# Expert tiles filled by the first 8 batches in front, their loads released by those batches' sends

## The chip, the cores and the metric

The kernel runs on one core of one Trainium2 chip. The metric is the device time of one execution in microseconds; lower is better.

## What is computed

Audio of 16 batches is cut into 939 overlapping frames each and turned into 128 coefficients a frame (a windowed cosine transform). One layer follows: an attention whose scores are weighted by a decay instead of a softmax, then a feed-forward part with a shared expert and 8 routed experts, of which each frame uses 2.

```python
h = tok(x)                                    # (16, 939, 128)
h = h + attn(layernorm(h))
xt = layernorm(h).reshape(-1, 128)
shared = silu(xt @ sw1) * (xt @ sw3) @ sw2
scores = xt @ gate_w.T
idx = top_k(scores + biases, 2); p = sigmoid(top_k(scores, 2)); p = p / sum(p)
y_e = (silu(xt @ w1[e]) * (xt @ w3[e])) @ w2[e]     # for the 2 chosen experts of a row
out = h + shared + sum over the 2 chosen of p_e * y_e
```

## The kernel before

It has two halves. In the first a loop over the 16 batches, pipelined in stages, computes transform, attention, shared expert and routing, and GpSimd sends each routed row (with its weight and its destination) to the region of its expert in a DRAM tensor `routed`: 16 indirect DMAs of 120 rows per batch (L451). Rows of a batch stand behind those of the batches before it in each region.

In the second half the experts' rows are worked off in tiles of 256 rows, called slots; there are 125 of them (`SLOTS`). For slot t SP loads a tile of `routed` into one of 8 buffers (`RING`, L389), TensorE transposes it (L1331), ScalarE copies the transposes (L662), TensorE makes the two up-projections (L1088 to L1090), ScalarE applies SiLU (L669), VectorE multiplies (L1046), TensorE makes the down-projection (L1353), VectorE weights the rows into one of 4 buffers (`YS`, L1057), and GpSimd scatters them to a DRAM tensor `results` by two indirect DMAs (L491). `slot_step` of each engine handles three slots at once: iteration `it` loads or transposes slot it, up-projects slot it - 1, down-projects slot it - 2. A load into a buffer waits until the results of the slot 8 earlier have been sent. From slot 72 on the results of finished batches are loaded back by SP (L398, L400), added to the residual by VectorE and stored.

`slot_steps` drives all engines: slots 0 to 7 written out, a counted loop over turns of 8 slots up to slot 71, slots 72 to 79 written out with load-backs, another counted loop, and a tail.

Which rows a slot holds is decided by tables that VectorE computes between the halves (L984 to L1032), from the number of rows that each expert got. Slots are ordered in groups: the tiles that the first 8 batches fill or begin come first (`CUTS` = 8), then those up to batch 12, 14, 15 and 16, so that batches can be finished in that order. For each group VectorE makes an entry for each slot that may belong to it, by comparing and reducing over up to 17 ends of regions (L1011 to L1030). `table_ready` rises to 1 after the first group and to 2 after the last; VectorE's own slot loop stands behind the table.

Before the first load SP issues 8 fillers, tiles of null rows that end each expert's region (L366, after 7 others long before), and then waits in this order:

```python
            for u in range(2):
                sp.wait_ge(rows_sent[u], 16 * TOP * TILES * B // 2)
            sp.wait_ge(filler_sent, 16 * (SPARE + E))
            sp.wait_ge(table_ready, 1)
```

At slot 7 SP and TensorE also wait for `table_ready` 2. GpSimd's queue holds the row sends of all batches and then the result sends, in order.

Of the kernel before, what the change touches and what calls it, by code (L numbers as in the profile page):

```python
# [8 lines left out]
BF16 = mybir.dt.bfloat16  # L9
# [7 lines left out]
B = 16  # L17
# [3 lines left out]
L = 120  # L21
# [19 lines left out]
def slots_most(batches):  # L41

    return (TOP * batches * FRAMES + E * (R - 1)) // R


def slots_least(batches):

    return -(-TOP * batches * FRAMES // R)


CUTS = (8, 12, 14, 15, B)
GROUPS = len(CUTS)
MASKED = sum(c <= B - 4 for c in CUTS)
SLOTS = slots_most(B)
SPARE = SLOTS - -(-TOP * B * FRAMES // R)
# [3 lines left out]
YS = 4  # L59
BACK_TURN = -(-(slots_most(CUTS[0]) - 2) // RING) + 1  # L60
TURNS = SLOTS // RING
ADDED = 2 * (TURNS - BACK_TURN)
ENDS = GROUPS * (E + 1) - 1
LEAD = 4
# [15 lines left out]
def audio_tower(nc, x_t, tok_ident, coefs_t, small, exp_bits, masks, route, tiles, sw13, sw2, w13, w2,  # L80
                routed, results, out):
    with ExitStack() as ctx:
        def sb(name, shape, dt=F32):
            return ctx.enter_context(nc.sbuf_tensor(name, shape, dt))
# [65 lines left out]
        assigned = sb("assigned", [L, TILES, E], BF16)  # L150
        assigned_sum = sb("assigned_sum", [L, E])
        taken = sb("taken", [L, E], BF16)
        taken_cut = sb("taken_cut", [L, GROUPS - 1, E], BF16)
        place = sb("place", [L, TILES, E])
        chosen_place = sb("chosen_place", [L, TILES * TOP, E])
        place_sum = sb("place_sum", [L, TILES * TOP])
# [4 lines left out]
        share_sum = sb("share_sum", [L, TILES])  # L161
        filler = sb("filler", [P, SUB, ROW])
        fill_row = sb("fill_row", [1, E], I32)
        row_weight = sb("row_weight", [1, ENDS])
        count_i = sb("count_i", [1, GROUPS, E], I32)
        tiles_i = sb("tiles_i", [1, GROUPS, E], I32)
        tiles_upto = sb("tiles_upto", [1, (GROUPS + 1) * (E + 1)])
        tiles_f = sb("tiles_f", [1, ENDS])
        region_move = sb("region_move", [1, ENDS])
        group_weight = sb("group_weight", [1, GROUPS - 1])  # L170
        group_base = sb("group_base", [1, GROUPS - 1])
        ones_e = sb("ones_e", [1, ENDS])
# [24 lines left out]
        hid_e = [buf[:, 0:HC * R].rearrange("p (c r) -> p c r", c=HC) for buf in (q_dec[1], xn_t[0])]  # L197

        (mv1, mv2), (ve1, ve2), (rstd1, rstd2) = ([buf[:, n * TILES:(n + 1) * TILES] for n in range(2)] for buf in (mv, ve, rstd))
        high, low = split[:, :, 0:C], split[:, :, C:2 * C]  # L200

        stage_w13 = resid[:, B - 4:B, :].rearrange("p b n -> p (b n)")
# [2 lines left out]
        ranges = []  # L205
        for g in range(GROUPS):
            first = max(g - 1, 0)
            a = LEAD + slots_least(CUTS[g - 1]) if g else 0
            b = LEAD + slots_least(CUTS[g]) if g < GROUPS - 1 else TABLE
            assert first == 0 or slots_most(CUTS[first - 1]) <= a - LEAD  # L210
            ranges.append((a, b, first, first * (E + 1), g * (E + 1) + E))
        slot_past, slot_sum = ([bufs[g % 2][0:1].rearrange("p a b -> p (a b)")[:, 0:(b - a) * (hi - lo)].rearrange("p (t e) -> p t e", e=hi - lo)
                                for g, (a, b, _, lo, hi) in enumerate(ranges)] for bufs in (xn, xn_dec))
# [91 lines left out]
                return t, (n - lag) % RING, turn + (n - lag) // RING  # L305
            return [slot(lag) for lag in range(3)]

        def slot_steps(eng, step, add_early=None):


            for it in range(RING):
                step(it, 0, it)
            with eng.Fori(1, BACK_TURN) as i:
                for n in range(RING):
                    step(i * RING + n, i, n)
            for n in range(RING):
                step(BACK_TURN * RING + n, BACK_TURN, n)
                if add_early:
                    add_early(0, 0, n)
            with eng.Fori(1, TURNS - BACK_TURN) as i:  # L320
                for n in range(RING):
                    step(i * RING + (BACK_TURN * RING + n), i + BACK_TURN, n)
                    if add_early:
                        add_early(i * 2, i, n)
            for it in range(TURNS * RING, SLOTS + 2):
                step(it, it // RING, it % RING)
# [16 lines left out]
        def _(sp):  # L343
# [22 lines left out]
                    sp.dma_start(routed[bass.ds(row, R), :].rearrange("(j p) w -> p j w", p=P),  # L366
                                 filler[:]).then_inc(filler_sent, 16)
            for u in range(2):
                sp.wait_ge(rows_sent[u], 16 * TOP * TILES * B // 2)
            sp.wait_ge(filler_sent, 16 * (SPARE + E))  # L370
            sp.wait_ge(table_ready, 1)

            at_row = []

            def slot_step(it, turn, n):
                s1 = slots(it, turn, n)[0]
                if s1:
                    t, v, used = s1

                    if isinstance(t, int) and t == RING - 1:  # L380
                        sp.wait_ge(table_ready, 2)

                    if n % 4 == 0:
                        at_row[:] = table_entries(mybir.EngineType.SP, slot_row, t + LEAD, 4, ROWS - R)
                    row = at_row[n % 4]

                    if positive(used):
                        sp.wait_ge(y_sent[v], 16 * SUB * used)
                    sp.dma_start(xg[v], routed[bass.ds(row, R), :].rearrange("(j p) w -> p j w", p=P)).then_inc(xg_loaded[v], 16)  # L389
# [13 lines left out]
            def add_early(b, turn, n):  # L403
# [8 lines left out]

                if n in (3, 7) and not isinstance(b, int):
                    store(sp, b + (n // 4 - 2))
            slot_steps(sp, slot_step, add_early)


            for b in range(ADDED, B):
# [258 lines left out]
        def _(dve):  # L677
# [61 lines left out]
            def step(it, pair, u):  # L739
# [235 lines left out]
                if isinstance(it, int) and 1 <= it < SPLITS:  # L975
                    if it == 1:
# [4 lines left out]


            dve.wait_ge(count_psum, 1)
            nc.vector.tensor_tensor(fill_row[:], P_O[0:1, (GROUPS - 1) * E:GROUPS * E], fill_base_s, ALU.add).then_inc(fill_row_ready, 1)  # L984

            nc.vector.memset(tiles_upto[:], 0.0).then_inc(table_step, 1)
            nc.vector.tensor_scalar(count_i[:], P_O[0:1, 0:GROUPS * E].rearrange("p (g e) -> p g e", g=GROUPS), R - 1.0, None, ALU.add).then_inc(table_step, 1)
            dve.wait_ge(table_step, 2)
            nc.vector.tensor_scalar(tiles_i[:], count_i[:], R.bit_length() - 1, None, ALU.logical_shift_right).then_inc(table_step, 1)
            dve.wait_ge(table_step, 3)  # L990
# [1 line left out]
            dve.wait_ge(table_step, 4)  # L992


            nc.vector.tensor_tensor(tiles_f[:], tiles_upto[:, E + 1:E + 1 + ENDS], tiles_upto[:, 0:ENDS], ALU.subtract).then_inc(table_step, 1)
            nc.vector.tensor_tensor(region_move[:], tiles_upto[:, 1:ENDS + 1], tiles_upto[:, E + 1:E + 1 + ENDS], ALU.subtract).then_inc(table_step, 1)
            dve.wait_ge(table_step, 6)
            nc.vector.tensor_tensor_scan(tiles_end[:], ones_e[:], tiles_f[:], 0.0, ALU.mult, ALU.add).then_inc(table_step, 1)
            nc.vector.scalar_tensor_tensor(out=row_weight[:], in0=region_move[:], scalar=float(R), in1=region_step_s,
                                           op0=ALU.mult, op1=ALU.add).then_inc(table_step, 1)  # L1000
            dve.wait_ge(table_step, 8)
            nc.vector.tensor_reduce(group_weight[:], row_weight[:, 0:(GROUPS - 1) * (E + 1)].rearrange("p (g e) -> p g e", e=E + 1), AX.X, ALU.add).then_inc(table_step, 1)
# [80 lines left out]
        def _(pe):  # L1083
# [223 lines left out]

            pe.wait_ge(place_step, 4 * B)
            pe.wait_ge(place_read, B)
            nc.tensor.matmul(P_O[:, 0:(GROUPS - 1) * E], ones_s[:], taken_cut[:].rearrange("p g e -> p (g e)"), start=True, stop=True)  # L1310
            nc.tensor.matmul(P_O[:, (GROUPS - 1) * E:GROUPS * E], ones_s[:], taken[:], start=True, stop=True).then_inc(count_psum, 1)
            pe.wait_ge(table_ready, 1)

            expert = []

            def slot_step(it, turn, n):
                s1, s2, s3 = slots(it, turn, n)

                if isinstance(it, int) and it == RING - 1:
                    pe.wait_ge(table_ready, 2)  # L1320

                if n % 4 == 0:
                    expert[:] = table_entries(mybir.EngineType.PE, slot_w, it, 8, (E - 1) * HC * C)


                if s1:
                    t, v, used = s1
                    pe.wait_ge(xg_loaded[v], 16 * used + 16)
                    for h in range(2):
                        for j in range(SUB):  # L1330
                            last = nc.tensor.transpose(P_T[v % 2][:].bitcast(F16)[:, h * R + j * P:h * R + (j + 1) * P],  # L1331
                                                       xg[v][:, j, h * C // 2:(h + 1) * C // 2].bitcast(F16), ident_h[:])
                    last.then_inc(xg_t_psum, 1)
                if s2:
                    t, v, used = s2
                    pe.wait_ge(xg_t_ready, t + 1)
                    if not s3 and positive(t - 1):
                        pe.wait_ge(hid_e_ready, t - 1)
                    pe.sem_inc(passed_pe, 1)
                    for bank, made, w in ((P_E1, e1_psum, 0), (P_E3, e3_psum, HID)):  # L1340
                        for hc in range(HC):
                            at = bass.ds(expert[n % 4 + 3] * 2 + (w + hc * C), C)
                            last = split_product(bank[v % 2][:, hc * R:(hc + 1) * R], w13_h[:, at], w13_l[:, at], xg_t[v % 2])
                        last.then_inc(made, 1)
                if s3:
                    t, v, used = s3
                    pe.wait_ge(hid_e_ready, t + 1)
                    if not s2 and positive(t - 1):
                        pe.wait_ge(ye_saved, t - 1)
                    for j in range(SUB):  # L1350
                        for hc in range(HC):
                            at = bass.ds(expert[n % 4 + 2] + hc * C, C)
                            last = nc.tensor.matmul(P_Y[v % 2][:, j * C:(j + 1) * C], hid_e[v % 2][:, hc, j * P:(j + 1) * P],  # L1353
                                                    w2_s[:, at], start=(hc == 0), stop=(hc == HC - 1))
                    last.then_inc(ye_psum, 1)
            slot_steps(pe, slot_step)


def constants():
# [61 lines left out]
```

## Time and profile before

| | |
|---|---|
| runs before, median (lowest to highest) | 907.3 us (902.4 to 908.9) |
| profiled execution | 907.19 us, its span 905.3 us |
| mean granted TensorE clock | 0.942 |
| busy: TensorE, VectorE, GpSimd | 85%, 66%, 63% of the span |

The span runs from the first to the last instruction; the rest of the execution's time lies around it. Times in the rows count from the span's start. The first half ends near 518 us with TensorE's last matmul, the second begins near 546 us.

### The profile page before, as it was taken

What the parts mean: (1) busy time and instruction counts of PE and PEld (TensorE: products, weight loads), DVE (VectorE), ACT (ScalarE), POOL (GpSimd) and SP (SyncE); (2) the same over time, 40 slices, a digit from 0 to 9 for tenths busy, and PEclk for the clock granted to TensorE, in tenths of its full rate; (3) what the DMA queues carried; (4) which work ended last, traced back from release to release, by engine and by line L of the source; (5) the groups of instructions that cost most, each with busy time, mean ns of one, the idle gap of its engine ahead of it and who ended that gap; (6) DMA issues with size and microseconds to landing.
All of it is one profiled execution on the core that took longest, in us unless ns stands there. A gap on an engine that the chain in (4) does not pass through costs nothing.

```text
span 905.3 us, 22641 instructions
## 1 busy us (share of the span) xinstructions
PE 768.6 (85%) x6614; PEld 660.8 (73%) x6615; DVE 596.8 (66%) x2355; ACT 441.9 (49%) x711; POOL 566.1 (63%) x554
## 2 busy tenths in 40 slices
PE   4689999999999989999886608999999989999880
PEld 4577787777877777877764407999988978888770
DVE  5366778877798768977767553555545546666663
ACT  1455676656665557556644303544444434444430
POOL 2111466766667666866657773777777767776761
PEclk9799999999999999999998758999999989999995
DMA  7000112222122111411111133333333378988886
GB/s 270 23 23 23 46 34 57 62 58 61 28 59 59 55 37 49 106 34 39 34 34 38 48 93 90 99 106 106 106 103 106 106 181 208 229 230 219 226 195 148
DMA packets 104377, 86.55 MB, mean 96 GB/s; under 512 B 12790, under 2 KB 94116, under 8 KB 104055
## 3 DMA queue, kind: packets, MB, share of 16 engines
q1 hardware_dynamic: 81328, 47.53, 21.6%
q0 software_dynamic: 16192, 31.30, 11.6%
q10 hardware_dynamic: 6791, 6.98, 2.4%
q8 instruction: 23, 0.38, 0.2%
q14 instruction: 43, 0.35, 0.1%
HBM read 44.78 MB, written 42.32 MB: 96 GB/s over the span
## 4 chain that ended last, share of the span: by engine, by line
PE 24%; DMA 8%; issue 7%; POOL 5%; DVE 3%; SPq 2%; ACT 1%; POOLq 0%; DVEq 0%; ACTq 0%
PE bank L1353 7%; PE bank L1088 4%; PE bank L1089 4%; PE bank L1090 4%; DMA results<-state,x_in 4%; POOL results L491 3%; PE bank L1331 2%; POOL routed L451 2%; DMA x_in<-routed 2%; DMA ret_t<-routed 2%; SPq L400 1%; PE bank L1237 1%; DMA state<-results 1%; SPq L389 1%; SPq L398 0%
## 5 line engine op out<-in xcount | busy, mean ns | idle before, releaser
L451 POOL DMA_INDIRECT routed<-rows,dst x256 | 261.0, 1020 | 139.3 <-issue 137.5
L491 POOL DMA_INDIRECT results<-state,x_in x190 | 188.6, 992 | 78.1 <-issue 52.1
L662 ACT COPY q_t<-bank 128x512 f16<-128x512 f16 x125 | 73.1, 585 | 197.9 <-PE bank L1331 192.5
L1088 PE MATMUL bank<-q_t,w_h 128*128 128x256 f16 x500 | 138.0, 276 | 0.0
L1089 PE MATMUL bank<-q_t,w_h 128*128 128x256 f16 x500 | 137.6, 275 | 0.0
L1090 PE MATMUL bank<-q_t,w_l 128*128 128x256 f16 x500 | 137.6, 275 | 0.0
L1046 DVE TENSOR_TENSOR q_dec<-q_t,bank 128x512 f32<-128x512 f32 x63 | 43.2, 686 | 65.2 <-ACT q_t L669 49.3
L1046 DVE TENSOR_TENSOR xn_t<-q_dec,bank 128x512 f32<-128x512 f32 x62 | 42.5, 686 | 62.9 <-ACT q_dec L669 60.8
L1331 PE MATMUL bank<-ident_h,x_in 128*128 128x128 f16 x380 | 38.1, 224 | 39.0 <-DMA x_in<-routed 38.9
L1057 DVE TENSOR_SCALAR state<-bank,x_in 128x128 f32<-128x128 f32 x190 | 57.9, 346 | 20.1 <-PE bank L1353 11.2
L491 POOL DMA_INDIRECT results<-state,ret_t x60 | 58.3, 972 | 20.0 <-issue 16.8
L1353 PE MATMUL bank<-w_s,q_dec 128*128 x504 | 67.5, 277 | 1.0 <-DVE q_dec L1046 1.0
L1353 PE MATMUL bank<-w_s,xn_t 128*128 x496 | 66.4, 277 | 0.0
L1237 PE MATMUL bank<-sw_s,hid 128*120 128x128 f32 x512 | 64.1, 279 | 1.6 <-DVE hid L751 1.6
L1353 PEld LDWEIGHTS bank<-w_s,q_dec 128*128 128x128 f32 x504 | 62.1, 194 | 1.9 <-issue 1.2
L567 ACT ACTIVATE gated<-bank 128x480 f32<-128x480 f32 x64 | 36.5, 570 | 55.0 <-DVE hid L751 30.6
L1353 PEld LDWEIGHTS bank<-w_s,xn_t 128*128 128x128 f32 x496 | 60.2, 192 | 2.7 <-issue 2.0
L1237 PEld LDWEIGHTS bank<-sw_s,hid 128*120 128x120 f32 x512 | 60.0, 187 | 2.8 <-DVE hid L751 2.5
L551 ACT COPY q_t<-bank 128x480 f32<-128x480 f32 x32 | 17.9, 559 | 88.3 <-PE bank L1156 88.3
L591 ACT ACTIVATE xn<-resid,shift,rstd 120x128 f32 (+1 forms) x128 | 50.9, 480 | 18.3 <-DVE shift L910 18.3
L1331 PEld LDWEIGHTS bank<-ident_h,x_in 128*128 128x128 f16 x380 | 27.8, 100 | 43.1 <-DMA x_in<-routed 41.6
L1115 PE MATMUL bank<-tok_ident_s,x_in 128*120 128x128 f32 x256 | 52.3, 288 | 6.9 <-DVE resid L758 2.9
(159 smaller groups left out, 1907.3 us busy)
## 6 DMA issues: line engine op xcount, KB each, us to landing
x_in<-routed SPq DMA_DIRECT2D x95, 132.0 KB
x_in<-x_t SPq DMA_DIRECT2D x16, 480.5 KB, 3.6
xn<-results SPq DMA_DIRECT2D x15, 420.0 KB
xn_dec<-results SPq DMA_DIRECT2D x14, 420.0 KB
out<-resid SPq DMA_DIRECT2D x10, 420.0 KB
routed<-rows,dst POOLq DMA_INDIRECT x256
ret_t<-routed SPq DMA_DIRECT2D x30, 132.0 KB
results<-state,x_in POOLq DMA_INDIRECT x190
```

Source lines behind the costliest of these rows:

```text
L451: nc.gpsimd.indirect_dma_start(routed, bass.IndirectOffsetOnAxis(dst[v][:, n:n + 1], 0), rows[v][:, k, j, :], None, bounds_check=ROWS - 1, ...
L491: nc.gpsimd.indirect_dma_start(results, bass.IndirectOffsetOnAxis(xg[v][:, j, C:C + 1].bitcast(I32), 0), y_s[v % YS][:, j, :], None, bound ...
L662: nc.scalar.copy(xg_t[v % 2], P_T[v % 2][:].bitcast(F16)[:, 0:2 * R].rearrange("p (h r) -> p h r", h=2)).then_inc(xg_t_ready, 1)
L1046: nc.vector.tensor_tensor(hid_e[v % 2], gate_e[v % 2].rearrange("p (c r) -> p c r", c=HC), P_E3[v % 2][:].rearrange("p (c r) -> p c r", c= ...
L1057: last = nc.vector.tensor_scalar(y_s[v % YS][:, j, :], P_Y[v % 2][:, j * C:(j + 1) * C], xg[v][:, j, C + 1:C + 2], None, ALU.mult)
L1088: nc.tensor.matmul(to, w_high, x[:, 0, :], start=True, stop=False)
L1089: nc.tensor.matmul(to, w_high, x[:, 1, :], start=False, stop=False)
L1090: return nc.tensor.matmul(to, w_low, x[:, 0, :], start=False, stop=True)
L1115: nc.tensor.matmul(P_H[0:L, j * C:(j + 1) * C], x_in[u][:, m:m + L], w_tok_s[:, 0, :], start=True, stop=False)
L1237: last = nc.tensor.matmul(P_H[0:L, j * C:(j + 1) * C], hid[o][:, hc, j * L:(j + 1) * L], sw2_s[:, hc, :], start=(hc == 0), stop=(hc == HC ...
L1331: last = nc.tensor.transpose(P_T[v % 2][:].bitcast(F16)[:, h * R + j * P:h * R + (j + 1) * P], xg[v][:, j, h * C // 2:(h + 1) * C // 2].bi ...
L1353: last = nc.tensor.matmul(P_Y[v % 2][:, j * C:(j + 1) * C], hid_e[v % 2][:, hc, j * P:(j + 1) * P], w2_s[:, at], start=(hc == 0), stop=(hc ...
```

## The change

The tables get a sixth group in front: the tiles that the first 8 batches fill completely, whatever the routing (at least 51, at most 58: `FULL_LEAST`, `FULL_MOST`). The tiles that they only begin come in the next group. SP's wait ahead of the first load asks for the sends of batches 0 to 7 alone and the table of the first group; all other sends, the fillers and the whole table are waited for at slot 48 (`FULL_TURNS` = 6 turns of 8), by SP and, for the table, by TensorE. For that the first counted loop of every engine is divided in two at slot 48. Some small tables now lie in buffers that are free by then.

```diff
 CUTS = (8, 12, 14, 15, B)
-GROUPS = len(CUTS)
+GROUPS = len(CUTS) + 1
+FULL_LEAST = -(-(TOP * CUTS[0] * FRAMES - E * (R - 1)) // R)
+FULL_MOST = TOP * CUTS[0] * FRAMES // R
+GROUP_LEAST = (FULL_LEAST,) + tuple(slots_least(c) for c in CUTS)
+GROUP_MOST = (FULL_MOST,) + tuple(slots_most(c) for c in CUTS)
...
+FULL_TURNS = FULL_LEAST // RING
...
-            a = LEAD + slots_least(CUTS[g - 1]) if g else 0
-            b = LEAD + slots_least(CUTS[g]) if g < GROUPS - 1 else TABLE
+            a = LEAD + GROUP_LEAST[g - 1] if g else 0
+            b = LEAD + GROUP_LEAST[g] if g < GROUPS - 1 else TABLE
...
-        def slot_steps(eng, step, add_early=None):
+        def slot_steps(eng, step, add_early=None, all_sent=None):
             for it in range(RING):
                 step(it, 0, it)
-            with eng.Fori(1, BACK_TURN) as i:
+            with eng.Fori(1, FULL_TURNS) as i:
+                for n in range(RING):
+                    step(i * RING + n, i, n)
+            if all_sent:
+                all_sent()
+            with eng.Fori(FULL_TURNS, BACK_TURN) as i:
                 for n in range(RING):
                     step(i * RING + n, i, n)
...
             for u in range(2):
-                sp.wait_ge(rows_sent[u], 16 * TOP * TILES * B // 2)
-            sp.wait_ge(filler_sent, 16 * (SPARE + E))
+                sp.wait_ge(rows_sent[u], 16 * TOP * TILES * CUTS[0] // 2)
             sp.wait_ge(table_ready, 1)
+            def all_sent():
+                for u in range(2):
+                    sp.wait_ge(rows_sent[u], 16 * TOP * TILES * B // 2)
+                sp.wait_ge(filler_sent, 16 * (SPARE + E))
+                sp.wait_ge(table_ready, 2)
...
-                    if isinstance(t, int) and t == RING - 1:
-                        sp.wait_ge(table_ready, 2)
...
-            slot_steps(sp, slot_step, add_early)
+            slot_steps(sp, slot_step, add_early, all_sent)
...
-            nc.vector.tensor_scalar(count_i[:], P_O[0:1, 0:GROUPS * E].rearrange("p (g e) -> p g e", g=GROUPS), R - 1.0, None, ALU.add).then_inc(table_step, 1)
+            nc.vector.tensor_scalar(count_i[:, 0, :], P_O[0:1, 0:E], 0.0, None, ALU.add)
+            nc.vector.tensor_scalar(count_i[:, 1:, :], P_O[0:1, 0:(GROUPS - 1) * E].rearrange("p (g e) -> p g e", e=E), R - 1.0, None, ALU.add).then_inc(table_step, 1)
...
-                if isinstance(it, int) and it == RING - 1:
-                    pe.wait_ge(table_ready, 2)
...
-            slot_steps(pe, slot_step)
+            slot_steps(pe, slot_step, all_sent=lambda: pe.wait_ge(table_ready, 2))
```

## Rows read from the trace of the kernel before

**Rows 1.** The page, part 1: busy time, share of the span, instructions.
```profile
PE 768.6 (85%) x6614; PEld 660.8 (73%) x6615; DVE 596.8 (66%) x2355; ACT 441.9 (49%) x711; POOL 566.1 (63%) x554
```

**Rows 2.** Windows view: busy time of each engine per stretch, clock, DMA share.
```profile
core 0: us, PE busy (x) PEld busy (x) DVE busy (x) ACT busy (x) POOL busy (x), PEclk, DMA share, GB/s
...
521.00:541.30 20.30, 0.00 (x0) 0.00 (x0) 12.84 (x34) 0.00 (x0) 15.43 (x16) 0.50 0.35 93
...
554.90:738.00 183.10, 179.74 (x1715) 165.19 (x1715) 92.79 (x215) 83.93 (x142) 139.53 (x144) 0.98 0.40 109
738.00:887.30 149.30, 130.83 (x1228) 117.53 (x1225) 99.91 (x214) 59.71 (x101) 107.34 (x107) 0.98 0.86 214
```

**Rows 3.** Timeline of GpSimd: start, duration, instruction, idle before it and releaser.
```profile
541.31 0.99 POOL L451 DMA_INDIRECT routed<-rows,dst  x1 [0.30 <-issue]
554.91 1.00 POOL L491 DMA_INDIRECT results<-state,x_in  x1 [12.61 <-DVE state L1057]
...
639.20 0.97 POOL L491 DMA_INDIRECT results<-state,x_in  x1 [0.30 <-DVE state L1057]
...
886.24 1.02 POOL L491 DMA_INDIRECT results<-state,x_in  x1 [0.30 <-issue]
```

**Rows 4.** Waits of GpSimd, 541 to 740, then 738 to 890: total, times, longest.
```profile
POOL results L491 <- issue: 37.8, 124, 0.3
...
POOL results L491 <- issue: 31.4, 94, 2.0
```

**Rows 5.** The chain that ended last: start, duration, what.
```profile
541.31 2.29 DMA routed<-rows,dst
544.71 2.71 DMA x_in<-routed
...
552.47 0.89 PE bank L1353 x8
554.89 0.89 PE bank L1353 x8
...
683.88 3.00 DMA results<-state,x_in
```

**Rows 6.** Timeline of VectorE, the table and the first slot.
```profile
518.57 0.13 DVE L987 TENSOR_SCALAR count_i<-bank 1x40 int32<-1x40 f32 x1
...
523.20 0.17 DVE L1030 TENSOR_SCALAR prob<-prob 1x63 int32<-1x63 f32 x1
...
529.89 0.29 DVE L1011 TENSOR_TENSOR xn<-tiles_end,tiles_s 1x136 f32<-1x136 f32 x1
...
531.81 0.52 DVE L1011 TENSOR_TENSOR xn<-tiles_end,tiles_s 1x357 f32<-1x357 f32 x1
...
534.73 0.16 DVE L1030 TENSOR_SCALAR prob<-prob 1x21 int32<-1x21 f32 x1
550.78 0.69 DVE L1046 TENSOR_TENSOR q_dec<-q_t,bank 128x512 f32<-128x512 f32 x1 [15.89 <-PE bank L1090]
...
553.40 0.61 DVE L1057 TENSOR_SCALAR state<-bank,x_in 128x128 f32<-128x128 f32 x2
```

**Rows 7.** Timeline of TensorE, its first slots.
```profile
546.39 0.61 PE L1331 MATMUL bank<-ident_h,x_in 128*128 128x128 f16 x4 [28.58 <-DMA x_in<-routed]
...
550.24 0.42 PE L1090 MATMUL bank<-q_t,w_l 128*128 128x256 f16 x1
...
551.10 0.28 PE L1089 MATMUL bank<-q_t,w_h 128*128 128x256 f16 x1
...
552.30 1.06 PE L1353 MATMUL bank<-w_s,q_dec 128*128 x8
```

**Rows 8.** SP's queue: issue of the fillers (timeline), last wait on them (waits).
```profile
519.28 4.93 SPq L366 DMA_DIRECT2D routed<-filler  x8
...
SPq L370 <- DMA routed<-filler: 3.5, 1, 3.5
```

**Rows 9.** One line's instructions: the row sends, duration min/median/max in ns.
```profile
L451 POOL DMA_INDIRECT routed<-rows,dst x256: 992/996/1460, 101.1 to 541.3; - x128
```

More of the change, by code:

```diff
@@ L152, in audio_tower @@
         taken = sb("taken", [L, E], BF16)
-        taken_cut = sb("taken_cut", [L, GROUPS - 1, E], BF16)
+        taken_cut = sb("taken_cut", [L, len(CUTS) - 1, E], BF16)
         place = sb("place", [L, TILES, E])
@@ L163, in audio_tower @@
         fill_row = sb("fill_row", [1, E], I32)
-        row_weight = sb("row_weight", [1, ENDS])
         count_i = sb("count_i", [1, GROUPS, E], I32)
         tiles_i = sb("tiles_i", [1, GROUPS, E], I32)
-        tiles_upto = sb("tiles_upto", [1, (GROUPS + 1) * (E + 1)])
-        tiles_f = sb("tiles_f", [1, ENDS])
-        region_move = sb("region_move", [1, ENDS])
         group_weight = sb("group_weight", [1, GROUPS - 1])
@@ L199, in audio_tower @@
         (mv1, mv2), (ve1, ve2), (rstd1, rstd2) = ([buf[:, n * TILES:(n + 1) * TILES] for n in range(2)] for buf in (mv, ve, rstd))
+        upto_end = (GROUPS + 1) * (E + 1)
+        spare_row = chosen_place[0:1].rearrange("p a e -> p (a e)")
+        tiles_upto, tiles_f = spare_row[:, 0:upto_end], spare_row[:, upto_end:upto_end + ENDS]
+        row_weight, region_move = (buf[0:1].rearrange("p j e -> p (j e)")[:, 0:ENDS] for buf in (raw, biased))
         high, low = split[:, :, 0:C], split[:, :, C:2 * C]
@@ L207, in audio_tower @@
             first = max(g - 1, 0)
-            a = LEAD + slots_least(CUTS[g - 1]) if g else 0
-            b = LEAD + slots_least(CUTS[g]) if g < GROUPS - 1 else TABLE
-            assert first == 0 or slots_most(CUTS[first - 1]) <= a - LEAD
+            a = LEAD + GROUP_LEAST[g - 1] if g else 0
+            b = LEAD + GROUP_LEAST[g] if g < GROUPS - 1 else TABLE
+            assert first == 0 or GROUP_MOST[first - 1] <= a - LEAD
             ranges.append((a, b, first, first * (E + 1), g * (E + 1) + E))
@@ L983, in _ @@
             dve.wait_ge(count_psum, 1)
-            nc.vector.tensor_tensor(fill_row[:], P_O[0:1, (GROUPS - 1) * E:GROUPS * E], fill_base_s, ALU.add).then_inc(fill_row_ready, 1)
-            nc.vector.memset(tiles_upto[:], 0.0).then_inc(table_step, 1)
-            nc.vector.tensor_scalar(count_i[:], P_O[0:1, 0:GROUPS * E].rearrange("p (g e) -> p g e", g=GROUPS), R - 1.0, None, ALU.add).then_inc(table_step, 1)
+            nc.vector.tensor_tensor(fill_row[:], P_O[0:1, (GROUPS - 2) * E:(GROUPS - 1) * E], fill_base_s, ALU.add).then_inc(fill_row_ready, 1)
+            nc.vector.memset(tiles_upto, 0.0).then_inc(table_step, 1)
+            nc.vector.tensor_scalar(count_i[:, 0, :], P_O[0:1, 0:E], 0.0, None, ALU.add)
+            nc.vector.tensor_scalar(count_i[:, 1:, :], P_O[0:1, 0:(GROUPS - 1) * E].rearrange("p (g e) -> p g e", e=E), R - 1.0, None, ALU.add).then_inc(table_step, 1)
             dve.wait_ge(table_step, 2)
@@ L992, in _ @@
             dve.wait_ge(table_step, 4)
-            nc.vector.tensor_tensor(tiles_f[:], tiles_upto[:, E + 1:E + 1 + ENDS], tiles_upto[:, 0:ENDS], ALU.subtract).then_inc(table_step, 1)
-            nc.vector.tensor_tensor(region_move[:], tiles_upto[:, 1:ENDS + 1], tiles_upto[:, E + 1:E + 1 + ENDS], ALU.subtract).then_inc(table_step, 1)
+            nc.vector.tensor_tensor(tiles_f, tiles_upto[:, E + 1:E + 1 + ENDS], tiles_upto[:, 0:ENDS], ALU.subtract).then_inc(table_step, 1)
+            nc.vector.tensor_tensor(region_move, tiles_upto[:, 1:ENDS + 1], tiles_upto[:, E + 1:E + 1 + ENDS], ALU.subtract).then_inc(table_step, 1)
             dve.wait_ge(table_step, 6)
-            nc.vector.tensor_tensor_scan(tiles_end[:], ones_e[:], tiles_f[:], 0.0, ALU.mult, ALU.add).then_inc(table_step, 1)
-            nc.vector.scalar_tensor_tensor(out=row_weight[:], in0=region_move[:], scalar=float(R), in1=region_step_s,
+            nc.vector.tensor_tensor_scan(tiles_end[:], ones_e[:], tiles_f, 0.0, ALU.mult, ALU.add).then_inc(table_step, 1)
+            nc.vector.scalar_tensor_tensor(out=row_weight, in0=region_move, scalar=float(R), in1=region_step_s,
                                            op0=ALU.mult, op1=ALU.add).then_inc(table_step, 1)
@@ L1309, in _ @@
             pe.wait_ge(place_read, B)
-            nc.tensor.matmul(P_O[:, 0:(GROUPS - 1) * E], ones_s[:], taken_cut[:].rearrange("p g e -> p (g e)"), start=True, stop=True)
-            nc.tensor.matmul(P_O[:, (GROUPS - 1) * E:GROUPS * E], ones_s[:], taken[:], start=True, stop=True).then_inc(count_psum, 1)
+            nc.tensor.matmul(P_O[:, 0:(GROUPS - 2) * E], ones_s[:], taken_cut[:].rearrange("p g e -> p (g e)"), start=True, stop=True)
+            nc.tensor.matmul(P_O[:, (GROUPS - 2) * E:(GROUPS - 1) * E], ones_s[:], taken[:], start=True, stop=True).then_inc(count_psum, 1)
             pe.wait_ge(table_ready, 1)
```

## The prediction

> **What bounds the kernel now.** I read the page first. GpSimd is busy 566.1 us and TensorE 768.6 us of the span [rows 1], an average over two very different halves, so I cut the span with the windows view at the places where the expert half begins. From 521 to 541.3 us TensorE does nothing at all, at a granted clock of 0.50, while VectorE is busy 12.84 us and GpSimd 15.43 us. From 554.9 to 738 us TensorE is busy 179.74 of 183.1 us, which looks as if it set the pace, and from 738 to 887.3 us the DMA share goes from 0.40 to 0.86 [rows 2].
>
> GpSimd's timeline shows what really sets the pace. Its last row send (L451) starts at 541.31 us, its first result send (L491) at 554.91 us after 12.61 us of idling, and the 67th at 639.20 us [rows 3]: (639.20 - 554.91) / 66 = 1.277 us each, 2.554 us for the two sends of a slot. The waits view over 541 to 740 us lists 124 idle pieces of L491 put down to issue, none longer than 0.3 us [rows 4]. So GpSimd runs back to back from its first result send, at its own rate. TensorE could go a little faster, but gets ahead of it and is held by the four result buffers. At the rate above 250 sends need 319.3 us. The last one starts at 886.24 us and takes 1.02 us [rows 3], so they took 332.4 us: the 13 us of stalls lie in the last part, where load-backs share the DMA. The time is therefore: GpSimd's start of result sends, plus 332.4 us, plus 18.0 us from 887.3 to the end.
>
> What makes GpSimd start so late? The chain of waits: the last row send lands 2.29 us after its start, and of the slot loads, which waited for it, one takes 2.71 us to land [rows 5]; TensorE's first transposes start at 546.39 us, its first down-projection at 552.30 us [rows 7], and VectorE has the first weighted rows at 553.40 to 554.01 us [rows 6]. GpSimd starts 0.90 us later. All that time it has nothing to do.
>
> **The change part by part.**
> *Removed:* the wait of SP for all row sends and all fillers ahead of the first load. What is left is the sends of batches 0 to 7, long done, and the table of the first group. *Where the loads move:* VectorE ends that first group at 523.20 + 0.17 = 523.4 us [rows 6]. The new first group has 55 entries of 8 instead of 63, 64 elements less in each of four operations. The 357-element form of L1011 takes 0.52 us and the 136-element form 0.29 us [rows 6], 1.04 ns an element: 0.27 us saved. The separate count operation costs 0.13 us at most, like the one that stands there [rows 6]. So 523.3 us. But SP has eight fillers to issue, from 519.28 on for 4.93 us [rows 8], so it is free at 524.2 us. In the run before, 2.79 us went from the landing of the row sends (541.31 + 2.29 = 543.60) over the first load to TensorE's transposes (546.39), hence 527.0 us at the earliest. The load stands behind the fillers in the same queue. The last wait on these lasted 3.5 us [rows 8], to 527.7 us, so 530.5 us at the latest. TensorE then needs 5.91 us to the end of the second up-projection (546.39 to 552.30), somewhat over 7 us if it stays at the half clock throughout. It is through at 533 to 537.6 us.
>
> *Added:* a sixth table group. Its operations are VectorE's. With 8 entries by 17 it has the size of the 136-element group, which took 529.89 to 531.81 = 1.92 us [rows 6]. The table ended at 534.73 + 0.16 = 534.9 us. It will end at 534.9 + 1.92 + 0.13 - 0.27 = 536.7 us. VectorE's slot loop stands behind it, so this is now what comes last in the start-up. First product 0.69 us [rows 6]: 537.4. TensorE's first down-projection takes 1.06 us before it goes on (552.30 to the weighted rows at 553.40, less the hop), twice that at half clock: 538.5 to 539.6. Weighting 0.61 us: 539.2 to 540.3. GpSimd's 0.90 us: 540.1 to 541.2 us. GpSimd's own row sends occupy it until 541.31 + 0.99 = 542.30, and with the usual 0.30 us gap it is free at 542.60 us. So table, loads and TensorE are hidden under the row sends by 1.4 to 2.5 us. Without that cover the extra group would cost its 1.8 us in full.
>
> Result: the start of result sends moves from 554.91 to 542.60, a gain of 12.31 us. A bigger gain at this place is excluded: GpSimd's queue is in order and the change leaves all 256 row sends ahead of it.
>
> *The second slot* could be late at half clock. TensorE does nothing from about 535 to 537.5 us, and before, the clock stood at 0.50 after such idling, its matmuls were 0.42 us long at 550.24, and 0.28 us at 551.10, 4.7 us after work resumed [rows 7]. A slot at full clock is 554.89 - 552.47 = 2.42 us [rows 5], at half clock 4.84. The second result is then at 541.2 + 4.84 = 546.0 where GpSimd wants it at 545.2: 0.8 us lost. If a third slot were cold too, it would cost 2.3 us more. Bounds 0 and 3.1. I take 0, since the rise came within two slots.
>
> *Waits at slot 48:* SP and TensorE wait there for all sends, fillers and the whole table, done by 543.6, 527.7 and 536.7 us. Behind SP's wait stand the loads of slots 48 on, behind TensorE's the whole slot. SP issues that load after the sends of slot 40, 542.6 + 41 x 2.554 = 647 us: a hundred microseconds of margin, no cost. The eight loads also pass GpSimd's last sends. They cost SP nothing, as it only waited. The ninth load waits for slot 0's results to land, about 3.00 us after the send [rows 5], near 548 us, while TensorE has loaded slots to chew on.
>
> *Order of tiles, loops, small buffers:* the same 125 slots run. Group order changes which expert's weights are addressed, all of them resident. Each engine's first loop becomes two. The nearest row is the entry into the existing loop at slot 8 and its eight passes, in which no gap of L491 exceeds 0.3 us [rows 4]. The far bound is 2.0 us, the longest such gap later [rows 4]. I take 0. The small tables move into other buffers at the same shapes.
>
> *The rest shifts rigidly.* Load-backs and stores from slot 73 on are released by slots, not by a time, and in both kernels TensorE is already held by the result buffers there. I take the 332.4 and 18.0 us over unchanged. Sum against the profiled execution's own 907.19 us, practically the median of the runs, 907.3: 907.19 - 12.31 = **894.9 us**.
>
> **Rivals.**
> *A, the first results come late.* The last five row sends now have expert work beside them (from 536.7 us), and the slowest of the 256 took 1.460 us against a median of 0.996 [rows 9]. If VectorE's work stretches all five like that, 5 x 0.46 = 2.3 us go, and the half clock takes up to 3.1 us: 907.19 - 12.31 + 5.4 = 900.3 us. Against it: the sends ran at the same 0.99 us beside the table. *The rule that bears on it:* the Trainium skill ("SBUF — State Buffer", section "SBUF: two separate sides") says that a VectorE copy in a two-port mode keeps GpSimd from writing descriptors. The trace agrees at most in the few long sends, and the new neighbours read PSUM; by the rule at its worst the sum would be A's.
>
> *B, no gain.* If the loads didn't overtake the sends, or the DMA-bound end gave all of it back, the time stays at 907. For it speaks the DMA share of 0.86 at the end; against it, that nothing there starts at a fixed time.
>
> *C, slower.* TensorE's stops, first for the table and then for the buffers, could keep the clock at half. A slot then costs 4.84 instead of 2.554 us, 2.3 us lost each. From the sixth slot at half clock the gain is gone, from the tenth on the kernel is over 1% slower: 894.9 + 10 x 2.3 = 918 us. For it: the clock of 0.50 while TensorE idles [rows 2]. Against it: 0.98 from 554.9 to 738 us although TensorE was held by the buffers there too.
>
> **How the numbers follow.** Forecast 0.78, A 0.12, B 0.05, C 0.05. Predicted: the forecast's 894.9. The runs before lie from 902.4 to 908.9, so the same shift gives 890.1 to 896.6; with the 3.1 us of a cold start above that, 890 to 900, which takes in most of A and leaves out B, C and the edges of the forecast, together under 2 in 10. A measurement tells about 1% from no change, that is 898.2 us and below for faster. The forecast brings 0.73 of its 0.78 there, A 0.04: faster 0.77. Same: the other 0.05 and 0.08 of these and B, less 0.01 for what I haven't thought of, 0.17. Slower: C and that 0.01, 0.06.
>
> **What the profile of the changed kernel would show.** First slot load near 525 us, first transposes at 527 to 531; table end near 536.7; first L491 at 542.6 with a gap of 0.30 instead of 12.61; the same 1.277 us per send up to slot 70; about 332 us from there to GpSimd's end. A first L491 after 545 speaks for A, transposes after 541 for B, a clock of 0.5 beyond 545 for C. If GpSimd starts at 542.6 and the end still moves by less than 9 us, the rigid shift is what was wrong.

## The result, and the profile after

The changed kernel takes 895.29 us (median, 893.2 to 895.68) beside 905.54 us of the kernel before (902.4 to 908.9): a ratio of 0.9897, with a 95% interval of 0.9871 to 0.9923: about 1%, and clear of no change. A later series on another chip gave 0.9862 (0.9816 to 0.9908). The profiled execution took 895.20 us with a span of 893.3, so the two profiled executions are 12.0 us apart.

GpSimd's timeline answers to [rows 3]: start, duration, instruction, in brackets the idle time ahead of it and what ended it. In the changed kernel the row sends are L465 and the result sends L505.

```profile
541.77 1.00 POOL L465 DMA_INDIRECT routed<-rows,dst  x1 [0.30 <-issue]
543.08 1.01 POOL L505 DMA_INDIRECT results<-state,x_in  x1 [0.31 <-issue]
...
624.86 0.97 POOL L505 DMA_INDIRECT results<-state,x_in  x1 [0.31 <-issue]
...
660.62 0.97 POOL L505 DMA_INDIRECT results<-state,ret_t  x1 [0.31 <-issue]
...
874.21 1.10 POOL L505 DMA_INDIRECT results<-state,x_in  x1 [0.30 <-issue]
```

The idle 12.61 us have become 0.31 us. From there on the pace is the one before: the 65th send starts at 624.86, (624.86 - 543.08) / 64 = 1.278 us each, and the last one ends at 875.31, 332.2 us after the first began (332.4 before). The span ends 18.0 us later, as before.

GpSimd's waits in the stretches from 541 to 727 and from 725 to 890 us answer to [rows 4] (total, times, longest; "issue" means that GpSimd waited for nothing that the profile shows):

```profile
POOL results L505 <- issue: 38.1, 125, 0.3
...
POOL results L505 <- issue: 30.5, 93, 2.0
```

and the windows view answers to [rows 2]: busy time of each engine, granted clock, DMA share.

```profile
521.00:541.77 20.77, 10.31 (x60) 7.86 (x61) 16.28 (x45) 4.04 (x7) 15.90 (x17) 0.59 0.57 143
543.08:725.00 181.92, 176.62 (x1696) 162.31 (x1693) 91.37 (x213) 84.00 (x142) 138.64 (x143) 0.99 0.39 109
725.00:875.30 150.30, 131.51 (x1236) 118.60 (x1234) 99.43 (x213) 59.77 (x101) 108.64 (x108) 0.98 0.87 214
```

While GpSimd sends the last rows, TensorE is now busy 10.31 us where it did nothing. The two later stretches have kept their shape.

What happens under the row sends is seen on the other three engines. SP's queue, timeline (fillers, eight loads, then the next six):

```profile
519.19 4.97 SPq L377 DMA_DIRECT2D routed<-filler  x8
524.85 3.99 SPq L403 DMA_DIRECT2D x_in<-routed  x6
529.05 1.05 SPq L403 DMA_DIRECT2D ret_t<-routed  x2
547.74 12.19 SPq L403 DMA_DIRECT2D x_in<-routed  x6
```

Its waits from 515 to 600 us hold none on row sends or fillers any more. The longest is the ninth load's, on slot 0's results:

```profile
SPq L403 <- DMA results<-state,x_in: 45.6, 17, 16.9
```

TensorE's timeline, answering to [rows 7]:

```profile
528.83 1.03 PE L1343 MATMUL bank<-ident_h,x_in 128*128 128x128 f16 x8 [11.10 <-DMA x_in<-routed]
...
535.27 0.27 PE L1105 MATMUL bank<-q_t,w_l 128*128 128x256 f16 x1
537.68 1.56 PE L1365 MATMUL bank<-w_s,q_dec 128*128 x8 [2.14 <-DVE q_dec L1061]
...
541.38 0.42 PE L1103 MATMUL bank<-q_t,w_h 128*128 128x256 f16 x1
541.60 0.32 PE L1104 MATMUL bank<-q_t,w_h 128*128 128x256 f16 x1
```

VectorE's, answering to [rows 6]: the separate count, the start of the new group and of the one behind it, the table's end, the first product, the weighted rows of slots 0 and 1.

```profile
518.48 0.09 DVE L1001 TENSOR_SCALAR count_i<-bank 1x8 int32<-1x8 f32 x1
...
523.36 0.29 DVE L1026 TENSOR_TENSOR xn<-tiles_end,tiles_s 1x136 f32<-1x136 f32 x1
...
525.23 0.68 DVE L1026 TENSOR_TENSOR xn<-tiles_end,tiles_s 1x510 f32<-1x510 f32 x1
...
536.48 0.16 DVE L1045 TENSOR_SCALAR prob<-prob 1x21 int32<-1x21 f32 x1
536.86 0.69 DVE L1061 TENSOR_TENSOR q_dec<-q_t,bank 128x512 f32<-128x512 f32 x1 [0.22 <-DVE prob L1045]
...
539.28 0.61 DVE L1072 TENSOR_SCALAR state<-bank,x_in 128x128 f32<-128x128 f32 x2 [1.14 <-PE bank L1365]
...
542.95 0.61 DVE L1072 TENSOR_SCALAR state<-bank,x_in 128x128 f32<-128x128 f32 x2 [0.15 <-PE bank L1365]
```

The first weighted rows are there at 539.89 us. In the kernel before, 0.90 us went from there to GpSimd's start [rows 3, 6]; with this hop GpSimd could have begun at 540.8. It was busy with its own sends until 542.77 and began at 543.08. That is a cover of 2.3 us: by so much the first weighted rows could have come later without delaying GpSimd.

### The profile page after: what moved, and what is told of

Same layout as the page of the kernel before. It is cut to its first block and busy times, and to the rows that moved or that the text cites. A ratio compares the mean times of both kernels' runs of the same rounds, so it can differ in the third digit from the quotient of the medians.

```text
span 893.3 us, 22654 instructions
## 1 busy us (share of the span) xinstructions
PE 769.7 (86%) x6614; PEld 662.1 (74%) x6615; DVE 598.8 (67%) x2363; ACT 441.8 (49%) x711; POOL 567.3 (64%) x554
## 5 line engine op out<-in xcount | busy, mean ns | idle before, releaser
L465 POOL DMA_INDIRECT routed<-rows,dst x256 | 261.7, 1022 | 136.9 <-issue 135.1
L505 POOL DMA_INDIRECT results<-state,x_in x190 | 189.0, 995 | 65.3 <-issue 51.6
L505 POOL DMA_INDIRECT results<-state,ret_t x60 | 58.3, 972 | 20.0 <-issue 16.5
L565 ACT COPY q_t<-bank 128x480 f32<-128x480 f32 x32 | 17.9, 560 | 89.5 <-PE bank L1171 89.5
L1130 PE MATMUL bank<-tok_ident_s,x_in 128*120 128x128 f32 x256 | 54.6, 298 | 6.8 <-DVE resid L772 2.8
L605 ACT ACTIVATE xn<-resid,shift,rstd 120x128 f32 (+1 forms) x128 | 51.0, 480 | 18.2 <-DVE shift L924 18.2
L484 POOL TENSOR_TENSOR rstd<-ve,half_neg 120x8 f32<-120x8 f32 x16 | 26.7, 1666 | 49.6 <-DVE ve L917 49.5
```

The costliest lines, as they stand in the source:

```text
L465: nc.gpsimd.indirect_dma_start(routed, bass.IndirectOffsetOnAxis(dst[v][:, n:n + 1], 0), rows[v][:, k, j, :], None, bounds_check=ROWS - 1, ...
L505: nc.gpsimd.indirect_dma_start(results, bass.IndirectOffsetOnAxis(xg[v][:, j, C:C + 1].bitcast(I32), 0), y_s[v % YS][:, j, :], None, bound ...
L1130: nc.tensor.matmul(P_H[0:L, j * C:(j + 1) * C], x_in[u][:, m:m + L], w_tok_s[:, 0, :], start=True, stop=False)
```

## The experiments

All are edits of the changed kernel. Theory G: the end is set by GpSimd's queue, that is by the later of its last row send and the first weighted rows, and then by some 332 us of result sends and 18 us behind them. The table splits each profiled execution accordingly. *Count* is the start of TensorE's count matmul, the last of the first half; *rows* the distance from there to the start of the last row send; *gap* from that to the first result send; *sends* from there to the end of the last one; *behind* from there to the end of the span. All in us, from the timelines; the ratio is that of the times to the kernel before on the same chip, with its 95% interval.

| run | count | rows | gap | sends | behind | median | ratio |
|---|---|---|---|---|---|---|---|
| before | 517.62 | 23.69 | 13.60 | 332.4 | 18.0 | 905.54 | 1 |
| changed | 517.53 | 24.24 | 1.31 | 332.2 | 18.0 | 895.29 | 0.9897 (0.9871 to 0.9923) |
| e1, wait for all first | 513.60 | 23.76 | 13.56 | 333.4 | 17.8 | 903.77 | 0.9999 (0.9973 to 1.0024) |
| e2, table 10 us longer | 513.08 | 26.05 | 7.69 | 334.1 | 18.3 | 900.26 | 0.9959 (0.9936 to 0.9983) |
| e3, table 1.7 us longer | 512.07 | 25.54 | 1.30 | 334.1 | 18.0 | 892.83 | 0.9882 (0.9864 to 0.9900) |
| e4, GpSimd 4.9 us more | 512.01 | 25.54 | 6.10 | 335.8 | 18.6 | 899.81 | 0.9961 (0.9943 to 0.9979) |
| e5, no low product | 510.99 | 25.50 | 1.30 | 333.9 | 17.9 | 892.27 | 0.9870 (0.9823 to 0.9918) |
| e6, wait at slot 8 | 511.12 | 24.26 | 1.30 | 331.8 | 18.3 | 890.00 | 0.9834 (0.9788 to 0.9880) |
| e7, sends before power | 512.99 | 22.96 | 1.30 | 330.5 | 18.2 | 888.74 | 0.9840 (0.9797 to 0.9883) |
| e8, changed again | 521.07 | 25.56 | 1.30 | 330.5 | 18.1 | 892.09 | 0.9862 (0.9816 to 0.9908) |
| e9, as e7 | 515.14 | 22.94 | 1.30 | 332.9 | 18.0 | 890.22 | 0.9829 (0.9796 to 0.9862) |
| e10, as e6 and e7 | 513.05 | 22.96 | 1.30 | 330.5 | 18.2 | 891.49 | 0.9874 (0.9830 to 0.9918) |

The first column shows why absolute times of different chips and executions say little here: the first half, which none of the edits lengthens, ends between 510.99 and 521.07 us. The ratios and the gaps are what tells, and medians where the chip is the same: before and e1 to e4 share one chip's series (before 903.97), e5 to e7 another (904.69), e8 to e10 a third (903.15).

**e1, the wait alone undone.**

```diff
             for u in range(2):
-                sp.wait_ge(rows_sent[u], 16 * TOP * TILES * CUTS[0] // 2)
+                sp.wait_ge(rows_sent[u], 16 * TOP * TILES * B // 2)
+            sp.wait_ge(filler_sent, 16 * (SPARE + E))
             sp.wait_ge(table_ready, 1)
```

> The changed kernel with one thing undone: SP waits for all row sends and all fillers ahead of the first load again; group order, six groups and the divided loop stay. Theory G (the end is set by the moment at which GpSimd can begin its result sends, 543.1 us in the changed kernel, plus about 332 us of sends and 18 us behind them): the first result send falls back to about 555.4 us (row sends end near 542.8, landing 2.3, load to first weighted rows and the hop some 11 us), the time to about 907 us, that of the kernel before. Rival O (part of the gain is due to the order of the tiles or the shorter first group): below 903 us.

The ratio is 0.9999 and the gap 13.56 us: the kernel before in all that counts. SP's waits show it stopped for the row sends again:

```profile
SPq L382 <- DMA routed<-rows,dst: 16.6, 1, 16.6
```

The absolute 907 us were not met (903.77); that chip's series of the kernel before was lower too (903.97), and the first half of the profiled execution ended 4 us earlier. Order of tiles, sixth group and divided loop bring nothing by themselves that shows beyond the interval, some 2.4 us either way; rival O falls, as the whole gain is gone.

**e2 and e3, a longer table.** 18 or 3 further comparisons behind the last group:

```diff
+            for k in range(18):          # or 3
+                dve.wait_ge(table_step, step_no + k)
+                nc.vector.tensor_tensor(slot_past[-1], tiles_end[:, lo:hi].unsqueeze(1).to_broadcast([1, b - a, hi - lo]),
+                                        tile_no_s[:, 0, a:b].unsqueeze(2).to_broadcast([1, b - a, hi - lo]), ALU.is_le).then_inc(table_step, 1)
```

> 18 further compare operations of 357 elements on VectorE behind the table (0.557 us from one to the next, 10.0 us), ahead of its slot loop; they change no result. In the changed kernel the first weighted rows were there at 539.9 us, so GpSimd could have begun at 540.8 and began at 543.1: 2.3 us of cover. Theory G: VectorE is late by 10.0, GpSimd's first result send at 550.8, time 895.3 + 7.7 = 903.0 us. Rival L (what counts is when the loads and TensorE start): 895.3. Rival V (VectorE's table stands on the path in full): 905.3.

> As the run with 18 further table operations, but 3 of them, 1.7 us, less than the 2.3 us of cover. Theory G: hidden, first result send still 0.3 us behind the last row send, 895.3 us. Rival V: 897.0 us, first result send at 544.8.

With 18 GpSimd's timeline has an idle stretch that VectorE ends:

```profile
534.74 1.24 POOL L465 DMA_INDIRECT routed<-rows,dst  x1 [0.30 <-issue]
...
537.58 1.24 POOL L465 DMA_INDIRECT routed<-rows,dst  x1 [0.30 <-issue]
539.13 1.00 POOL L465 DMA_INDIRECT routed<-rows,dst  x1 [0.30 <-issue]
546.82 1.00 POOL L505 DMA_INDIRECT results<-state,x_in  x1 [6.69 <-DVE state L1078]
```

and with 3 it has none:

```profile
537.61 0.99 POOL L465 DMA_INDIRECT routed<-rows,dst  x1 [0.30 <-issue]
538.91 1.00 POOL L505 DMA_INDIRECT results<-state,x_in  x1 [0.30 <-issue]
```

So 1.7 us are hidden, and of 10 us 7.69 - 1.30 = 6.4 us show, not the 7.7 expected. The reason is in the column *rows*: in that execution the last row send started 26.05 us after the count matmul instead of 24.24, so the cover was 4.1 us instead of 2.3, and 10.5 (the first weighted rows 32.83 us after the count, 22.36 in the changed kernel) less 4.1 is 6.4. Half a us of that is in two row sends of 1.24 us that ran beside the added comparisons; e3, with 3 comparisons, has 25.54. The medians of e2 and e3, on one chip, are 7.4 us apart. Rivals L (nothing shows) and V (all shows) both fall.

**e4, the same on GpSimd.**

```diff
             steps(pool, step)
+            for n in range(3):
+                nc.gpsimd.tensor_tensor(spent[n][:], ve2, half_neg[:], ALU.pow)
```

> Three further power operations of 120x8 on GpSimd (1.67 us each in its timeline, some 5.3 us with the gaps) between its last row send and its first result send; their results are not used. Theory G: there is no cover on this engine, first result send at about 548.4, time 895.3 + 5.3 = 900.6 us. Rival L: TensorE and the loads are as early as ever and the four result buffers take up the delay, under 897 us.

```profile
537.55 1.00 POOL L466 DMA_INDIRECT routed<-rows,dst  x1 [0.30 <-issue]
538.58 4.88 POOL L499 TENSOR_TENSOR spent<-ve,half_neg 120x8 f32<-120x8 f32 x3
543.65 1.04 POOL L508 DMA_INDIRECT results<-state,x_in  x1 [0.18 <-issue]
```

The gap grows by 4.8 us, and the ratio goes from 0.9897 to 0.9961, 5.8 us of 905. Beside e3, on the same chip, it is 7.0 us more. On VectorE 1.7 us were free and on GpSimd everything counts: the work that was added is in full on the path, as theory G has it. The result sends took 335.8 us here, 1.7 more than in e3 and more than in any other run; that part stays unexplained.

**e5, less work for TensorE.** The products with the low half of the up-projection weights are left out.

```diff
-                            last = split_product(bank[v % 2][:, hc * R:(hc + 1) * R], w13_h[:, at], w13_l[:, at], xg_t[v % 2])
+                            to = bank[v % 2][:, hc * R:(hc + 1) * R]
+                            nc.tensor.matmul(to, w13_h[:, at], xg_t[v % 2][:, 0, :], start=True, stop=False)
+                            last = nc.tensor.matmul(to, w13_h[:, at], xg_t[v % 2][:, 1, :], start=False, stop=True)
```

> The low half of the up-projection weights is left out of the slots: 8 instead of 12 up-projection matmuls per slot, so the products are less exact; TensorE's slot falls from 2.42 to about 2.0 us. Theory G (GpSimd's 2.554 us per slot set the pace of the expert half): same time, 895 us within 2, GpSimd's sends still 1.277 us apart, TensorE only idles more. Rival T (TensorE's pace counts): 125 x 0.43 = 54 us less, or at least 20 us less where only the first 70 slots follow it.

The windows view from 554.9 to 700 us, first this kernel:

```profile
554.90:700.00 145.10, 128.07 (x1140) 107.95 (x1137) 73.60 (x172) 65.27 (x114) 110.38 (x115) 1.00 0.37 105
```

then the changed one:

```profile
554.90:700.00 145.10, 143.85 (x1395) 132.81 (x1393) 75.44 (x175) 68.62 (x116) 110.56 (x114) 1.00 0.37 105
```

TensorE has 18% fewer matmul records and 15.8 us more idling, and GpSimd sends as many results in the stretch as before. The ratio, 0.9870 (0.9823 to 0.9918), doesn't stand clear of the changed kernel's 0.9897 (0.9871 to 0.9923) and 0.9862 (0.9816 to 0.9908). TensorE, busy 99% of that stretch, doesn't set its pace; rival T would have brought 20 to 54 us.

**e6, the wait at slot 8.** All else is waited for behind the eight loads, in one undivided loop.

```diff
-            with eng.Fori(1, FULL_TURNS) as i:
-                for n in range(RING):
-                    step(i * RING + n, i, n)
             if all_sent:
                 all_sent()
-            with eng.Fori(FULL_TURNS, BACK_TURN) as i:
+            with eng.Fori(1, BACK_TURN) as i:
```

> The wait for all sends, the fillers and the whole table is moved from slot 48 to slot 8, behind the eight loads that the ring holds, and the loop is one again. The ninth load has to wait for slot 0's results in any case, until 547.7 us in the changed kernel, after the last row send has landed (545). Theory G: only the eight early loads matter, 895.3 us within 2. Rival S (loads of slots 8 to 47 also have to run free of the sends): later than 897.5, with SP's waits on row sends in its place. If the divided loop cost something, this one is faster than 893.

```profile
SPq L385 <- DMA routed<-rows,dst: 13.9, 1, 13.9
```

SP waits 13.9 us for the row sends at slot 8, and nobody waits for SP: gap 1.30, *sends* 331.8. Rival S falls: the gain needs the eight early loads and no more. The time was 5 us under that of the changed kernel on another chip, which by the expectation speaks for a cost of the divided loop. But the first half of the profiled execution had ended at 511.12 us, and e5, which has the divided loop, is only 2.3 us slower on this chip, with overlapping intervals. The last series below takes the question up.

**e7, GpSimd's queue shortened.** In the step that sends batch 13, 11 instead of 9 row sends go ahead of the last power operation.

```diff
-                    send_rows(*s5, range(9))
+                    early = 11 if isinstance(it, int) and it == B + 1 else 9
+                    send_rows(*s5, range(early))
...
-                    send_rows(*s5, range(9, 11))
+                    send_rows(*s5, range(early, 11))
```

> In the step in which GpSimd sends batch 13 (the last with a power operation between the sends) 11 instead of 9 row sends go ahead of the power operation for batch 15, for whose input GpSimd idled 2.44 us. Two sends are 2.6 us, so the power operation comes some 0.3 us later. Theory G: the last row send ends about 2.3 us earlier, near 540.5; the first weighted rows (then near 540.1, the hop to GpSimd 541.0) become the later of the two by half a us; first result send near 541.1, time 893.3 us, 2 us less than the changed kernel. Rival L: 895.3 or, with the power operation later, up to 895.7.

*Rows* is 22.96 us, less than in any run without the edit (23.69 to 26.05). GpSimd was still the later one; that VectorE would be late by half a us was a miss. Its first weighted rows stood ready at 535.83 us, with the hop 536.73, and GpSimd began at 537.25: half a us of cover is left. The time is 888.74 us, 3.5 us under e5 on the same chip, with overlapping intervals.

**e8 to e10, one chip.** The changed kernel, the edit of e7, and those of e6 and e7 together.

> The changed kernel itself, beside the two runs that follow, on one chip. By the runs so far its ratio to the kernel before is 0.988 to 0.990, some 10 us less; last row send and first result send 1.3 us apart.

> Two row sends ahead of the last power operation, as before, now on the same chip as the changed kernel. Theory G: from TensorE's count matmul to the last row send 1 us less than in the changed kernel or more (its idle gap before the power operation is filled), time 1 to 2.3 us less than the changed kernel. Theory N (the difference between the earlier runs came from the chips and from a first half that ends earlier or later from one execution to the next): the same as the changed kernel within 1 us.

> Both edits: the wait for all sends moved to slot 8 behind the eight early loads (one loop again), and two row sends ahead of the last power operation. Theory G: the wait is free, so the same as the run with the sends alone, 1 to 2.3 us less than the changed kernel. Theory D (the divided loop costs time by itself, as the earlier run with the wait at slot 8 was 5 us faster than the changed kernel on another chip): 4 to 6 us less than the changed kernel.

In e9 the gap of 2.44 us ahead of the power operation is down to 1.19:

```profile
485.94 1.67 POOL L485 TENSOR_TENSOR rstd<-ve,half_neg 120x8 f32<-120x8 f32 x1 [1.19 <-DVE ve L918]
```

*Rows* is 22.94 and 22.96 in e9 and e10, 25.56 in e8, so the shortening of the queue repeats. In the times it doesn't stand out: 892.09, 890.22 and 891.49 us with overlapping intervals. Theory D isn't borne out: with one loop the time is 0.6 us under that of the changed kernel, where 4 to 6 us less were expected. Between G and N for e9 the times decide nothing. Whether the edit makes a faster kernel than the changed one stays open; the column *rows* speaks for 1.3 to 2.6 us (22.95 against 24.24 and 25.56), and the times can't tell so little.

## Why the prediction was right

*The start-up, step by step.* First slot load near 525: 524.85. First transposes at 527 to 531: 528.83. Up-projections through at 533 to 537.6: 535.54. The new group 1.92 us: 525.23 - 523.36 = 1.87. Table end 536.7: 536.64. First weighted rows at 539.2 to 540.3: 539.89. Cover 1.4 to 2.5 us: 2.3. The extra group was thus hidden, and e2 and e3 show that a longer table is hidden up to the cover only.

*The start of the result sends*, the term that carries the sum, was given as 542.60 and came at 543.08, with the gap that was expected. The 0.48 us are the row sends', which ended that much later (541.77 against 541.31 for the start of the last). The forecast took their end over as if it were fixed, and this step missed, if by little. Up to 517.6 us the queue stood where it had stood before (517.62 against 517.73 for the 19th send from the end), but from there to the last send it took 24.15 us instead of 23.58. Some sends in between are longer. GpSimd's timeline in the changed kernel:

```profile
525.49 1.30 POOL L465 DMA_INDIRECT routed<-rows,dst  x1 [0.31 <-issue]
527.10 1.12 POOL L465 DMA_INDIRECT routed<-rows,dst  x1 [0.30 <-issue]
...
533.77 1.19 POOL L465 DMA_INDIRECT routed<-rows,dst  x1 [0.30 <-issue]
```

The kernel before has only one like them in that stretch, which the prediction overlooked when it said that the sends ran at 0.99 us beside the table:

```profile
532.04 1.17 POOL L451 DMA_INDIRECT routed<-rows,dst  x1 [0.30 <-issue]
```

All four ran beside VectorE's table operations of 510 or 357 elements (in the changed kernel those from 525.23 and 533.56 us, in the one before those from 531.81 us), as did the two of e2. In e1, whose loads wait, the same 18 steps take 24.23 us, so neither the early loads nor the expert work are needed for it. That the table operations stretch single sends is likely from this, but not shown: no run took them away, and other sends beside them took their usual 1.00 us, in e2 as in the kernel before.

Luck had a share in how near the forecast came. The count matmul moved by up to 10 us between executions, and the row sends behind it by 2.4 us. That the two profiled executions had their count matmul within 0.09 us of each other made the agreement of 894.9 with 895.20 us better than the method deserves. The base helped too: 907.19 us was near the median of the three runs known then; with the fourth the median is 905.54, from where the same 12.3 us would have given 893.2.

*The rest.* 332.4 and 18.0 us were taken over unchanged; they came as 332.2 and 18.0. Over the runs the sends took 330.5 to 335.8 us, so a rigid shift holds within some 3 us. The gain by medians, 905.54 - 895.29 = 10.3 us, is under the 12.3 us of the sum, and its interval reaches from 7 to 11.7 us, just short of it; the profiled pair gave 12.0. The other kernels with the changed one's gap and unshortened row sends gained 11.1 (e3), 12.4 (e5), 14.7 (e6) and 11.1 us (e8) by medians, so the size is right within some 2 us, e6 apart.

*The rivals.* A (late first results): the last five row sends, which have expert work beside them, weren't stretched: they took 0.99 to 1.00 us. What was lost are the 0.48 us above, further ahead, beside the table, where A had 2.3 and the half clock's 3.1. Over all row sends the durations are those of [rows 9]:

```profile
L465 POOL DMA_INDIRECT routed<-rows,dst x256: 992/997/1468, 98.6 to 541.8; - x128
```

The Trainium skill ("SBUF — State Buffer", section "SBUF: two separate sides") says that a VectorE copy in a two-port mode keeps GpSimd from writing descriptors. In this trace no row send lasted longer than 1.47 us, and whether the table operations beside the long ones are of that kind is not shown. B (no gain) is e1's kernel. C (half clock): the windows view has the granted clock, last but two in each row.

```profile
534.90:535.50 0.60, 0.60 (x6) 0.32 (x4) 0.57 (x2) 0.53 (x1) 0.30 (x2) 1.00 0.00 0
...
539.50:541.50 2.00, 2.00 (x12) 1.44 (x11) 0.39 (x2) 1.10 (x2) 1.66 (x2) 0.50 0.19 51
542.00:545.00 3.00, 3.00 (x32) 2.87 (x31) 1.75 (x4) 1.18 (x2) 2.39 (x3) 1.00 0.19 57
```

The clock had already risen in the second slot's up-projections, fell again after TensorE's 2.14 us without work, and rose again at 541.60, where the matmuls went from 0.42 to 0.32 us. Slot 1's rows were ready at 543.56, GpSimd wanted them at 545.67. From 543.08 to 725 us the clock was 0.99.

*What was costed at nothing.* The waits at slot 48 cost nothing: from 600 us to the end SP's waits are all for results that have to land, none for row sends, fillers or the table. The first result send of the second loop, slot 46's, is the one at 660.62 in the fence of GpSimd's timeline, with a gap of 0.31 us. The Trainium skill ("Runtime: NRT & Kernel Launch", section "Instruction fetch mechanics") says that a taken branch to code outside the fetched pages stalls the sequencer; neither that row nor e10 beside e8 shows such a stall at the additional loop. What the loop's entry cost the other engines, if anything, didn't reach GpSimd.

## What to carry to other kernels

Find the engine whose queue runs without idle time beyond its own short gaps, not the one with the largest busy share: TensorE was busy 99% and fewer matmuls gained nothing that shows (e5), while GpSimd's 76% was its full rate, each send with 0.3 us behind it. An earlier start was then worth what it took out of that queue's idle time and no more, here 12.3 us although the loads moved by 19 us; what was placed under the queue's other work was free up to the cover (2.3 us in the changed kernel's profile) and cost in full beyond it. And since a ring of eight buffers stops the loads anyway, the early release was needed for those eight alone (e6).

## What the runs showed of the hardware

The first half's length differs by 10 us between executions, about as much as the whole change brings; on one chip e8 and e10 are 8 us apart. The windows view of the stretch from 0 to 100 us in e8 (count matmul at 521.07 us):

```profile
0.00:100.00 100.00, 73.79 (x525) 64.06 (x526) 59.18 (x262) 47.02 (x87) 14.82 (x22) 0.91 0.22 77
```

and in e6 (511.12):

```profile
0.00:100.00 100.00, 72.91 (x542) 63.31 (x543) 59.22 (x262) 49.23 (x90) 16.00 (x23) 0.95 0.22 77
```

The granted clock was lower and 17 fewer matmul records stand where the first half ended later. That goes with the clock at the start, but the clock differs later too (0.97 against 1.00 from 200 to 300 us), the two executions are from different chips, and that the clock explains all 10 us is not shown.
